# A graph block on one core: list 2 ranked beside the first edge loop and dealt beside the second, the scattered slots joined later, look-ups ahead of transposes

**Profiler page.** One profiled execution on the slowest core, in us unless ns is written; L12 is line 12 of the kernel. 1 busy time (PEld: TensorE's weight loads), 2 busy tenths in 40 slices (PEclk: granted clock), 3 DMA queues, 4 the chain that ended last, 5 costly groups with the idle time before them and its releaser, 6 DMA issues. The chain is left out here.

```text
span 2283.5 us, 36114 instructions
## 1 busy us (share of the span) xinstructions
PE 1489.4 (65%) x9242; PEld 1278.2 (56%) x9243; DVE 1730.0 (76%) x4155; ACT 816.9 (36%) x2298; POOL 1278.3 (56%) x1215
## 2 busy tenths in 40 slices
PE   0696085667666767366666556663599898888870
PEld 0353054566656666235555556562489887887760
DVE  8996628888878888746666667666659999997568
ACT  0696043333333333231111111111267767763320
POOL 0588104777777777037777777771047777770000
PEclk9998577988879877687777787775679999998555
DMA  4000012333333333233333333334102121226213
GB/s 97 1 2 2 8 34 79 100 97 100 100 101 98 103 99 96 18 101 101 100 100 101 101 100 100 101 98 101 57 18 44 35 44 35 41 38 164 57 34 113
DMA packets 70758, 166.67 MB, mean 73 GB/s; under 512 B 24353, under 2 KB 33555, under 8 KB 70334
## 3 DMA queue, kind: packets, MB, share of 16 engines
q0 software_dynamic: 51968, 112.20, 19.8%
q1 hardware_dynamic: 17846, 49.31, 7.6%
q10 hardware_dynamic: 770, 3.20, 0.4%
HBM read 138.15 MB, written 26.37 MB: 72 GB/s over the span
## 5 line engine op out<-in xcount | busy, mean ns | idle before, releaser
L429 POOL DMA_INDIRECT region_k<-kv_tab,idx x832 | 849.2, 1021 | 462.4 <-issue 215.7
L734 PE MATMUL PS<-ident,region_x 128*125 128x128 bf16 x848 | 111.9, 266 | 401.1 <-DVE region_x L1154 401.1
L1198 DVE TENSOR_TENSOR region_a<-PS,region_k 128x512 f32<-128x512 f32 x208 | 143.6, 690 | 260.5 <-DMA region_k<-kv_tab,idx 177.5
L445 POOL DMA_INDIRECT region_c<-gate_tab,idx x280 | 289.6, 1034 | 85.2 <-issue 67.6
L734 PEld LDWEIGHTS PS<-ident,region_x 128*125 128x125 bf16 x848 | 80.9, 163 | 449.5 <-DVE region_x L1154 448.7
L767 PE MATMUL PS<-region_c,region_v 125*128 x1680 | 316.7, 348 | 0.5 <-ACT region_v L544 0.5
L743 PE MATMUL PS<-region_v,region_x 128*125 128x136 f32 x1664 | 311.6, 347 | 0.0
L743 PEld LDWEIGHTS PS<-region_v,region_x 128*125 128x125 f32 x1664 | 294.3, 255 | 0.0
L767 PEld LDWEIGHTS PS<-region_c,region_v 125*128 125x128 f32 x1680 | 279.9, 251 | 0.8 <-issue 0.8
L553 ACT ACTIVATE region_v<-att 128x32 f32<-128x32 f32 x208 | 47.7, 229 | 647.9 <-DVE att L1206 647.9
L1172 DVE TENSOR_TENSOR region_x<-PS,region_x 125x136 f32 x832 | 242.3, 291 | 18.6 <-PE PS L743 7.9
(11 more groups left out here) (237 smaller groups left out, 2513.8 us busy)
## 6 DMA issues: line engine op xcount, KB each, us to landing
region_k<-kv_tab,idx POOLq DMA_INDIRECT x832
expert_tab<-region_k SPq DMA_DIRECT2D x25, 448.0 KB
region_a<-expert_tab SPq DMA_DIRECT2D x13, 448.0 KB
kv_tab<-region_b SPq DMA_DIRECT2D x10, 560.0 KB
region_c<-gate_tab,idx POOLq DMA_INDIRECT x280
region_x<-in_x SPq DMA_DIRECT2D x1, 2800.0 KB
x_tab<-region_x SPq DMA_DIRECT2D x5, 560.0 KB
region_x<-x_tab SPq DMA_DIRECT2D x1, 2800.0 KB
```

Source lines behind the costliest of these rows:

```text
L429: nc.gpsimd.indirect_dma_start(out=kv[:, g % RB1, j, :], out_offset=None, in_=kv_tab, in_offset=bass.IndirectOffsetOnAxis(ap=idx[0][:, g * ...
L445: nc.gpsimd.indirect_dma_start(out=GAT[:, c, :], out_offset=None, in_=gate_tab, in_offset=bass.IndirectOffsetOnAxis(ap=idx[1][:, c:c + 1], ...
L734: last = nc.tensor.transpose(bank16(par)[0:S_.shape[2], j * 128:(j + 1) * 128], S_[:, j, :], ident16[:, :])
L1198: o.did(v.tensor_tensor(prod[:, :, :], bank(2 + par).rearrange("p (j d) -> p j d", j=G), kv[:, rb, :, 0:D], ALU.mult))
```

**Starting point.**

| what | us |
|---|---|
| median of 3 runs (lowest to highest) | 2283.85 (2275.67 to 2284.85) |
| profiled execution, its time | 2285.35 |
| its span | 2283.5 |
| VectorE busy | 1730.0 (76%) |
| TensorE busy | 1489.4 (65%) |
| GpSimd busy | 1278.3 (56%) |
| scatters of list 1 (L418), 96 | 133.0 busy, 101.6 idle before them by issue |
| one dealing step of list 1 on VectorE, 201.79 to 205.24 | 3.45 |
| list 2 on VectorE: ranking, 243.30 to 266.82 (scan 13.49); placing, 343.51 to 366 (one reduction of 10.91) | 23.5 and 22.5 |
| GpSimd in the first edge loop, 465 to 565 | 77.46 busy, 75 gathers |
| GpSimd in the second edge loop, 1135 to 1235 | 76.97 busy, 76 gathers |
| VectorE before products (L1198), both loops | 177.5 idle for gathered rows |
| granted clock of TensorE, 2104 to 2217 (gate stage) | 0.50 |

**Computes.**

```python
edges = stack([src, dst])                        # 50000 edges, 3125 nodes, x is 3125 x 256
x = x + gnn(layernorm(x), edges, ...)            # two layers gt_layer, 8 heads of 16
x = x + ffn(layernorm(x)[None], ..., ffn_edges)  # 32768 edges, 4 experts

def gt_layer(edge_index, embeds, qT, kT, vT, ln_s, ln_b):
    rows, cols = edge_index
    q, k, v = embeds[rows] @ qT, embeds[cols] @ kT, embeds[cols] @ vT   # by head
    expAtt = exp(clip(einsum('ehd,ehd->eh', q, k), -10, 10))
    att = expAtt / (segment_sum(expAtt, rows)[rows] + 1e-8)
    out = segment_sum(att * v, rows) + embeds
    return layernorm(out) * ln_s + ln_b

# in ffn: attention over ffn_edges gives every node scores of 4 experts, with a softmax
# over the incoming edges of a node (segment_max, segment_sum); the best two experts,
# gelu(x @ W1[e] + b1[e]) @ W2[e] + b2[e], are added with softmax weights
```

**Change tried.** List 2 is loaded after the first node stage. Its ranking and placing, before two blocks of VectorE work of their own, are cut into pieces that follow the groups of the first edge loop (`list_2_beside`), whose loop is written out in the programs of TensorE and VectorE; it is dealt beside the second loop. The last 112 edges a partition of list 1 are scattered, not 96, so that 36 steps of dealing are left of 38; the table is read back on GpSimd's queue, and its values are added just before the first edge loop (`add_scattered`). In the gate stage TensorE looks up chunk c + 2 before it transposes chunk c + 3. Scratch for list 2 lies in other regions. `part_number`, `tiles_needed`, `slots_past` and `column_number` hold instructions that stood in `ranks` and `places`; `list_1` is `ranks(0)` and `places(0)` in one.

```diff
-    SCATTERED = 96
+    SCATTERED = 112
...
+        COUNTED, MAPPED = 43, 55
...
-            for r in range(RING):
-                sp.wait_ge(s_scattered[r], 16 * SCATTERED // RING)
-            sp.dma_start(slots_, slot_tab.rearrange("(p t) d -> p t d", p=128)).then_inc(s_slots, 16)
...
+                if l == 0:
+                    load_list(1, ffn_edges[1, :], ffn_edges[0, :])
...
+            for r in range(RING):
+                pool.wait_ge(s_scattered[r], 16 * SCATTERED // RING)
+            nc.gpsimd.dma_start(slots_, slot_tab.rearrange("(p t) d -> p t d", p=128)).then_inc(s_slots, 16)
...
-                        if l == 0:
+                        if l == 1:
...
-            count_tiles(1)
...
-                if l == 0:
+                if l == 1:
...
-                with pe.Fori(0, IT1) as it:
+                def groups(it):
...
-                        if l == 0 and r // SPREAD < STEPS and r % SPREAD == SPREAD - 1:
+                        if l == 0 and g == COUNTED + 2:
+                            count_edges(1)
+                        if l == 0 and g == COUNTED + 6:
+                            count_tiles(1)
+                        if l == 0 and g == MAPPED - 2:
+                            count_past(1)
+                        if l == 1 and r // SPREAD < STEPS and r % SPREAD == SPREAD - 1:
...
                 if l == 0:
+                    for it in range(IT1):
+                        groups(it)
+                else:
+                    with pe.Fori(0, IT1) as it:
+                        groups(it)
                     close_slots(1, slots2)
...
-                if c + 3 < NC:
-                    transposed_S2(c + 3)
                 if c + 2 < NC:
                     at[c + 2] = tiles_of(c + 2)
                     look_up(c + 2, at[c + 2])
+                if c + 3 < NC:
+                    transposed_S2(c + 3)
                 add_messages(c, at.pop(c))
...
-                if i == 0:
-                    dve.wait_ge(s_slots, 16)
-                    own.did(v.scalar_tensor_tensor(idx[i][:, 0:T], bank(banks[0])[:, 0:T], float(MID), slots_[:, :, 0], ALU.add, ALU.add))
-                    own.did(v.scalar_tensor_tensor(loc[i][:, 0:T], bank(banks[1])[:, 0:T], -1.0, slots_[:, :, 1], ALU.add, ALU.add))
-                    return
-                own.did(v.tensor_scalar(idx[i][:, 0:T], bank(banks[0])[:, 0:T], float(MID), None, ALU.add))
+                own.did(v.tensor_scalar(held_idx if i == 0 else idx[i][:, 0:T], bank(banks[0])[:, 0:T], float(MID), None, ALU.add))
                 own.did(v.tensor_scalar(loc[i][:, 0:T], bank(banks[1])[:, 0:T], -1.0, None, ALU.add))
+            def add_scattered():
+                dve.wait_ge(s_slots, 16)
+                own.did(v.tensor_tensor(idx[0][:, 0:T1], held_idx, slots_[:, :, 0], ALU.add))
+                own.did(v.tensor_tensor(loc[0][:, 0:T1], loc[0][:, 0:T1], slots_[:, :, 1], ALU.add))
...
+            def list_2_beside(g):
+                P, J, T, s = P2, J2, T2, D_[1]
+                key, p_, t_, c_ = place[1], part_of[1][:, 0:J], kt[1][:, 0:J], tcol[1][:, 0:J]
+                hot_p, cnt_p = hot[1], counts[0:P, 0:NT * J]
+                HOT, SCAN, PLACE, SUM, LAST = 5, COUNTED - NT, MAPPED + 1, MAPPED + 1 + NT, MAPPED + 1 + NT + 8
+                assert HOT + 13 <= SCAN and LAST + 3 < IT1 * R1
+                own.wait()
+                if g == 1:
+                    dve.wait_ge(s_lists, 64)
+                    own.did(v.tensor_copy(key, key_i[1][:, :]))
+                if g == 2:
+                    part_number(1, p_, key)
+                if g == 3:
+                    own.did(v.scalar_tensor_tensor(t_, p_, -float(NT), key, ALU.mult, ALU.add))
+                if HOT <= g < HOT + 13:
+                    for b in range(2 * (g - HOT), min(2 * (g - HOT) + 2, NT)):
+                        own.did(v.tensor_scalar(hot_p[:, b * J:(b + 1) * J], t_, float(b), None, ALU.is_equal))
+                if SCAN <= g < SCAN + NT:
+                    of_tile = slice((g - SCAN) * J, (g - SCAN + 1) * J)
+                    own.did(v.tensor_tensor_scan(cnt_p[:, of_tile], hot_p[:, of_tile], hot_p[:, of_tile], 0.0, ALU.add, ALU.max))
+                if g == COUNTED:
+                    v.tensor_copy(cnt[0:P, :], by_tile(cnt_p)[:, :, J - 1]).then_inc(s["cnt"], 1)
+                if g == COUNTED + 4:
+                    dve.wait_ge(s["total"], 1)
+                    tiles_needed(1)
+                if g == COUNTED + 8:
+                    dve.wait_ge(s["base"], 1)
+                    own.did(v.tensor_copy(ends[:, :], up_to[1]))
+                    own.did(v.tensor_scalar(base[0:P, :], bases[1], -1.0, None, ALU.add))
+                if g == COUNTED + 9:
+                    slots_past(1)
+                if g == COUNTED + 10:
+                    own.did(v.tensor_scalar(other_end[1][:, 0:J], pay_i[1][:, :], -float(MID), None, ALU.add))
+                    own.did(v.tensor_scalar(p_, p_, 1.0, None, ALU.add))
+                if g == MAPPED:
+                    dve.wait_ge(s["map"], 1)
+                    own.did(v.tensor_copy(tmap[1][0:1, 0:T], maps[1]))
+                if PLACE <= g < PLACE + NT:
+                    b = g - PLACE
+                    of_tile = slice(b * J, (b + 1) * J)
+                    own.did(v.scalar_tensor_tensor(cnt_p[:, of_tile], cnt_p[:, of_tile], base[0:P, b:b + 1], hot_p[:, of_tile], ALU.add, ALU.mult))
+                if SUM <= g < SUM + 8:
+                    of_columns = slice(32 * (g - SUM), min(32 * (g - SUM) + 32, J))
+                    own.did(v.tensor_reduce(key[:, of_columns], cnt_p.rearrange("p (b j) -> p j b", b=NT)[:, of_columns, :], AX.X, ALU.add))
+                if g == LAST:
+                    column_number(c_, key)
+                if g == LAST + 1:
+                    own.did(v.scalar_tensor_tensor(lane[1][:, 0:J], c_, -128.0, key, ALU.mult, ALU.add))
+                if g == LAST + 2:
+                    for a, none in ((tcol[1], -1.0), (part_of[1], 0.0), (lane[1], 0.0), (other_end[1], 0.0)):
+                        own.did(v.memset(a[:, J2:JD], none))
...
+            dve.wait_ge(s_lists, 32)
+            list_1()
...
-            ranks(1)
...
-                    places(1)
-                    for a, none in ((tcol[1], -1.0), (part_of[1], 0.0), (lane[1], 0.0), (other_end[1], 0.0)):
-                        own.did(v.memset(a[:, J2:JD], none))
-                    own.wait()
+                    add_scattered()
...
-                with dve.Fori(0, IT1) as it:
+                def groups(it):
...
-                        beside = l == 0 and r // SPREAD < STEPS
+                        beside = l == 1 and r // SPREAD < STEPS
...
+                        if l == 0:
+                            list_2_beside(g)
...
                 if l == 0:
+                    for it in range(IT1):
+                        groups(it)
+                else:
+                    with dve.Fori(0, IT1) as it:
+                        groups(it)
+                if l == 1:
                     keep_slots(1, (6, 7))
                     own.wait()
```

More of the change, by code:

```diff
@@ L127, in parts @@
                 at += n
-        part_of, kt, pay, pos, tcol, key1, pay1, key2, pay2, column, past = parts(
-            region_c, J1, J1, J1, J1, J1, J1, J1, J2, J2, T1, T1)
+        part_of, kt, pay, pos, tcol, key1, pay1, column, past = parts(
+            region_c, J1, J1, J1, J1, J1, J1, J1, T1, T1)
+        column_i = column.bitcast(i32)
+        hot2, place2, kt2, past2, key2, pay2 = parts(region_b, 3200, 256, 128, T1, J2, J2)
+        past = [past[0:NT - 1, :], past2[0:NT - 1, :]]
         key_i = [key1[0:P1, :].bitcast(i32), key2[0:P2, :].bitcast(i32)]
         pay_i = [pay1[0:P1, :].bitcast(i32), pay2[0:P2, :].bitcast(i32)]
-        column_i = column.bitcast(i32)
-        past = past[0:NT - 1, :]
+        kt = [kt[0:P1, :].bitcast(f16), kt2[0:P2, :].bitcast(f16)]
         cend = sb("cend", [128, NT + 1])
@@ L160, in graph_block_kernel @@
         tcol = [tcol[0:P1, :], tcol2[0:P2, :]]
-        lane = [kt[0:P1, :].bitcast(f16)[:, J1:2 * J1], lane2[0:P2, :].bitcast(f16)]
+        lane = [kt[0][:, J1:2 * J1], lane2[0:P2, :].bitcast(f16)]
         other_end = [pay[0:P1, :].bitcast(f16)[:, 0:J1], pay2_16[0:P2, :].bitcast(f16)]
@@ L188, in graph_block_kernel @@
         rden = rden.rearrange("p (t h) -> p t h", t=NT)
-        hot2, place2 = parts(region_k[:, CH * D + NT * H:], NT * J2 // 2, J2)
         hot = [region_b[0:P1, 0:NT * J1 // 2].bitcast(f16), hot2[0:P2, :].bitcast(f16)]
-        place = [pos[0:P1, :], place2[0:P2, :]]
+        place = [pos[0:P1, :], place2[0:P2, 0:J2]]
         xnT = xnT.rearrange("p (k a n) -> p k a n", k=CH, a=2)
@@ L201, in graph_block_kernel @@
         prod = region_a[:, behind + CH * DM:behind + CH * DM + G * D].rearrange("p (j d) -> p j d", j=G)
-        slots_, sent, sent_to = parts(region_v, 2 * T1, 2 * SCATTERED, SCATTERED)
```

(79 more changed lines are left out.)

**Effect.** The kernel now needs 3.0% less time.

The changed kernel took 2213.43 us (median of 4 runs, 2213.16 to 2214.57) beside 2284.35 us for the kernel before (its median with a fourth run). The ratio is 0.9699, 95% interval 0.968 to 0.9717: faster by 3%. The runs further down were each taken beside the kernel before once more, which then had a median of 2280.2 or 2282.92 us, so they are compared by their ratios to it. The profiled execution took 2213.55 us, its span is 2211.7 us; VectorE is busy for 1726.6 us, 3.4 us less than before, so what went is almost all idle time and not work.

The account below looks back on a forecast made before the run. The prediction took VectorE to bound the preparation and GpSimd's gather issue the edge loops. It summed 2284 - 62 (preparation) - 5 (node stage end) + 2 (edge loops) - 7 (gate stage) = 2212 us, range 2199 to 2230.

Parts of the forecast that it names:

- The preparation: Before the first node stage: joining and ranking later and two dealing steps fewer start the statistics near 206, minus 62 us.
- Sixteen more scatters hidden, two dealing steps saved: Preparation and node stage: added scatters end near 264, before the join near 300; each dealing step saved is 3.45 us.
- The end of the first node stage: Placing of list 2 goes, but the last projected rows need about 4 us to land: about minus 5 us.
- The edge loops: Both loops stay bound by GpSimd issuing gathers: together plus 2 us, with plus 0 to 15 for reductions and written-out loop.
- the strongest way to a slower kernel: Edge loop: engines wait 0.7 us in each of 104 groups, giving back 73 us, ending at 2285; chance of slower 0.02.
- The gate stage: Look-ups run while VectorE builds the next selection: about 0.44 us less in each of some 16 chunks, minus 7 us.

**Why the prediction was right.**

It forecast 2212 us, faster, and 2213.43 us was measured. That the total is as close as 1.4 us is in part luck: two terms missed by 1.3 us, one each way, and the interval of the measured ratio is about 4 us to each side. The terms one by one:

**The preparation, 62 us of gain forecast, 61.8 measured. This is the main cause of the result.** Before the change VectorE finished dealing list 1, then stood idle for 33.07 us until the slots that GpSimd scattered through memory had come back, and only then ranked list 2, in 23.5 us. Neither was needed by the node stage that followed. The change moves the join to where its values are first used, behind the node stage, and the ranking beside the first edge loop. The node stage then starts at 206.05 instead of 267.89. The runs show the share of the parts. With the late join alone, put into the kernel before, the kernel took 2249.39 us beside 2280.2, and the node stage started 29.4 us earlier. With the join put back to its early place in the changed kernel it took 2272.36 us, a ratio of 0.9965 for 0.9699 and so about 61 us more, since VectorE waited 61.45 us and the node stage started at 267.72. About 23 of these 61 us are the sixteen more scatters (the table was read back at 261.45, for 238.02 in the changed kernel with 96), and 7.4 the two dealing steps that they save. So the late join is worth about 31 us by itself, here as in the kernel before, and it is what hides the longer scattering. The other 32.5 us of the gain are mostly the ranking done elsewhere (23.5), two steps less (6.9) and not waiting for list 2 at the start (0.85, first work on the list at 7.42 for 8.27); 1.2 us are left over. With the early join and 112 scatters nothing of the 61.8 us is left; with the early join and 96 some 23 of it would be, an estimate that no run tests.

**Sixteen more scatters hidden, two dealing steps saved: right.** The last scatter is issued at 257.4 and the join comes at 281.7, with no wait for it. The forecast had the join near 300, so the room was smaller than it thought: VectorE reaches the join when its own work of the node stage is done, and the last projected rows leave ScalarE 11 us after that. With 96 scattered and 38 steps the node stage started 7.4 us later and the kernel took 2218.22 us, about 6.8 us more by the ratios (0.9729 for 0.9699).

**The end of the first node stage, 5 us forecast, 6.3 measured: right, for two reasons of which one was not seen.** Of the 22.5 us of placing only what outlasted the writing of K and V to memory could be gained. The write and the meeting of the engines took 5.2 us after the last rows (292.80 to 297.98), not the 4 that the estimate gave. Against that the stage itself was 2.3 us shorter, which the prediction had not: the last ten projections took 4.02 us at a granted clock of 1.00, where they had taken 6.07 us at 0.60. Windows of both kernels, the last one of each the one with those projections (columns: window, its length, busy us and instructions of PE, PEld, DVE, ACT and POOL, granted clock, share and GB/s of DMA), first the kernel before:

```profile
343.00:350.00 7.00, 4.56 (x15) 1.71 (x13) 6.68 (x18) 4.17 (x15) 0.00 (x0) 0.92 0.23 69
350.00:357.00 7.00, 6.33 (x11) 3.08 (x11) 6.97 (x10) 3.11 (x12) 0.00 (x0) 0.60 0.06 23
```

and the changed kernel:

```profile
280.00:286.00 6.00, 4.47 (x15) 1.98 (x14) 1.79 (x5) 2.80 (x11) 0.00 (x0) 1.00 0.00 0
286.00:293.00 7.00, 4.96 (x15) 2.10 (x15) 0.00 (x0) 4.44 (x16) 0.00 (x0) 1.00 0.29 91
```

The clock fell from its upper level of 2.4 GHz before the last window in the one and not in the other; why it did is not shown by any run.

**The edge loops, 2 us of loss forecast, 2.0 measured over both loops, the stages between them and the experts, 1.8 in the loops alone.** The loops are paced by GpSimd, which issues gathers one after another. In the changed kernel, a window with ranking beside, one with nearly all of the long reductions, and one with dealing beside:

```profile
395.00:495.00 100.00, 62.71 (x378) 57.70 (x378) 78.83 (x190) 15.49 (x38) 77.31 (x75) 0.76 0.34 98
...
720.00:760.00 40.00, 21.86 (x146) 20.11 (x145) 33.43 (x73) 5.71 (x14) 30.86 (x31) 0.83 0.34 99
...
1050.00:1150.00 100.00, 67.75 (x479) 62.21 (x477) 84.34 (x230) 34.28 (x85) 77.25 (x75) 0.85 0.34 99
```

GpSimd keeps its 75 to 77 gathers in 100 us, and 31 in the 40 us where VectorE also has reductions of 1.51 us, the largest pieces. The first loop took 567.9 us for 568.9, and the second 566.3 for 563.5. The dealing of list 2 left the first loop as the ranking and placing came, and the second loop, which got it, took 2.8 us more. If dealing weighs the same in both loops, the ranking and placing, about 46 us before the change, and the written-out loop cost the first loop 1.8 us together; no run parts them. No wait of any size came with the written-out loop: the strongest way to a slower kernel, 0.7 us more in each of 104 groups, did not come about.

**The gate stage, 7 us forecast, 5.7 measured: the size nearly right, one step not as described.** The forecast was that with look-ups run while VectorE builds the next selection, messages that are ready are added 0.44 us sooner in each chunk (the two times that it read, 2117.95 and 2118.49, are 0.54 apart). A chunk takes 6.64 instead of about 7.07 us. With the old order put back into the changed kernel the stage took 159.5 us instead of 154.2, so the order is what does it. But the time between ready messages and the first adding did not go: it is 0.55 us in the chunk shown, for 0.54 before. What became shorter is the adding of the sixteen, 1.75 us for 2.17.

The trace shows what paces a chunk. VectorE builds and weighs for 4.30 us in both kernels, and waits for the adding before it builds again. In the kernel before the sixteen matmuls of an adding start 0.12 us apart or more. In the changed kernel the first six to nine of most chunks start about 0.05 us apart and the others 0.12 us or more. Over chunks 2 to 15 of the changed kernel the first starts 0.23 to 0.72 us after the messages are ready, but the last always 2.03 to 2.13 us after, which is about sixteen times 0.124 us. So the messages, and not the end of the transposes, set the end of the adding: 4.30 us on VectorE, 2.30 until the adding ends, and 0.04 until VectorE goes on make the 6.64. The forecast was right that building, weighing and adding are the round that is left.

TensorE has 1.16 us without work, put down to issue, before each look-up; the sixteen tile numbers of the look-up are loaded there. With the numbers loaded four at a time the idle time was 1.80 us a chunk, in four parts, and the stage took 2.7 us longer. The messages then lay ready for 1.53 us before they were added, and the adding took 1.00 us: in that run TensorE's round sets the pace. That the loads are the cause of the 1.16 us is likely and not shown, and no run shows that less of it would make the changed kernel faster.

**What to carry to other kernels.**

When an engine waits for a side path, ask where the value is first used, and join there: here the late join alone gave 31 us. Then the side path has room, and work can be moved onto it until its end comes near the join: sixteen more scatters cost nothing that shows with the late join, and about 23 us of waiting with the early one. Small pieces of work fit beside a loop that another engine paces, as long as they fit into the idle time of a group: pieces up to 1.5 us did here, in groups of about 5.3 us (75 gathers, four to a group, in 100 us). Where pieces begin to cost was not tried.

**What the hardware showed that was not expected.**

- A long scan on VectorE held up an indirect DMA issue of GpSimd until the scan was over. With the late join alone one scatter, begun 0.61 us after a scan of 13.49 us, lasted 13.87 us and ended 1.0 us after the scan, where 1.19 us is usual; the trace has this once. The scatter reads its rows and offsets from SBUF. The Trainium skill, in "SBUF — State Buffer", section "Who interferes with whom", says that a VectorE instruction with two inputs in SBUF contends with a GpSimd instruction that reads SBUF. This scan has two inputs in SBUF, and the trace agrees. Cut into 25 pieces of 0.68 us beside the first edge loop, as in the changed kernel, it made the gather beside a piece last 1.20 us or a little more instead of 0.95:

```profile
406.55 0.95 POOL L439 DMA_INDIRECT region_k<-kv_tab,idx  x1 [0.30 <-issue]
407.80 1.20 POOL L439 DMA_INDIRECT region_k<-kv_tab,idx  x1 [0.30 <-issue]
408.31 0.68 DVE L1058 TENSOR_TENSOR_SCAN region_a<-region_b 128x256 f32<-128x256 f16 x1
409.30 0.95 POOL L439 DMA_INDIRECT region_k<-kv_tab,idx  x1 [0.30 <-issue]
```

- Matmuls that had been held back only by TensorE's other work start closer together than matmuls that had been waiting for their data. At a granted clock of 0.50 (the lower level, 1.2 GHz) in both runs, sixteen matmuls of 60 columns, each with a weight load of its own, started 0.05 us apart (1.00 us for all) when their data had been ready for 1.4 us or more, and 0.124 us apart in the kernel before (2.17 us for all), where the data became ready about half a microsecond before the first. That TensorE's instructions are prepared one after another, ahead of time when they may be, would explain both; no run tests it. So the time from ready data to the last matmul can be longer than the matmuls need, and the start of the first says little about it.
- Loading tile numbers in fours did not hide the loads: 0.31 to 0.34 us of idle time stayed after each 0.57 us of matmuls, and the idle time of a chunk grew from 1.16 to 1.80 us.
